# Eight-expert, recurrence, sixteen-expert and attention stages on one core: owner marks in wide operations, tile lists by partition, results by pairs, later groups normalised inside the attention batches

### What does this kernel compute?

```python
x = x + 0.5 * ffn0(layernorm(x))     # 8 experts of 176, top 2, plus a shared expert of 352   stage 0, "f0"
x = x + hgrn(layernorm(x))           # gated linear recurrence over the sequence              stage 1, "h"
x = x + 0.5 * ffn0(layernorm(x))     # the same weights again                                 stage 2, "f0"
x = x + 0.5 * ffn1(layernorm(x))     # 16 experts of 128, top 2, plus a shared expert of 128  stage 3, "f1"
x = x + attention(layernorm(x))      # 4 heads of 64, softmax over the 256 tokens of a row    stage 4, "a"
x = x + 0.5 * ffn1(layernorm(x))     #                                                        stage 5, "f1"

# ffn: scores = sigmoid(x @ gate); two experts by top_k(scores + bias); w = their scores / their sum
# out = sum over the two of w_e * (silu(x @ G_e) * (x @ U_e)) @ W_e  +  (silu(x @ sg) * (x @ su)) @ sd
# attention: q, k, v = x @ W + b; softmax(q k^T / 2) v; then @ Wo + bo
```

### What was edited?

Six things are done. (1) `mark` makes the marks of several token tiles with three wide `tensor_tensor` operations on broadcast operands (the first into an array of its own), where before each token tile had two `tensor_scalar` operations. In f1 the first choice's marks stand before the last two shared hidden products instead of behind them. (2) The tile lists are computed with one routed tile per partition on 8 or 16 columns, where before each partition computed all 39 or 47 tiles on up to 47 x 16 columns; TensorE transposes the two columns into bank 7 and VectorE copies them out. In f0 the transposes and a wait for the copies stand on TensorE ahead of `shared_down(0)`. (3) Results are loaded back in eight pairs of token tiles rather than four groups, and `combine` goes by pairs. (4) The output is stored by pairs. (5) In the combine after the last stage the shared part of the last group is added ahead of the first group's results rather than ahead of the second's. (6) In attention, groups 2 and 3 are combined and their scales computed before the batches, but ScalarE normalises them in batches 0 and 1 and TensorE transposes them, a pair per half step, in batches 1 and 2.

```diff
-                first = y_rows[s["kind"]][0:T, :].rearrange("(g t p) d -> g p t d", g=NG, p=P)
-                second = y_rows[s["kind"]][T:2 * T, :].rearrange("(g t p) d -> g p t d", g=NG, p=P)
-                for g in range(NG):
-                    sp.dma_start(XN[:, g * GT:(g + 1) * GT, :], first[g]).then_inc(s["y_in"][g].sem, 16)
-                    sp.dma_start(Y2[:, g * GT:(g + 1) * GT, :], second[g]).then_inc(s["y_in"][g].sem, 16)
+                first = y_rows[s["kind"]][0:T, :].rearrange("(u t p) d -> u p t d", t=2, p=P)
+                second = y_rows[s["kind"]][T:2 * T, :].rearrange("(u t p) d -> u p t d", t=2, p=P)
+                for u in range(2 * NG):
+                    sp.dma_start(XN[:, 2 * u:2 * u + 2, :], first[u]).then_inc(s["y_in"][u].sem, 16)
+                    sp.dma_start(Y2[:, 2 * u:2 * u + 2, :], second[u]).then_inc(s["y_in"][u].sem, 16)
                 if s["kind"] == "f0" and stages[n + 1]["kind"] == "f1":
                     load_now(sp, "f1_experts")
             last = stages[-1]
-            out_t = out.rearrange("(g t p) d -> g p t d", g=NG, p=P)
-            for g in range(NG):
-                sp.wait_ge(*last["x_new"](GT * (g + 1)))
-                sp.dma_start(out_t[g], X[:, g * GT:(g + 1) * GT, :]).then_inc(out_stored, 16)
-            sp.wait_ge(out_stored, 16 * NG)
+            out_t = out.rearrange("(u t p) d -> u p t d", t=2, p=P)
+            for u in range(2 * NG):
+                sp.wait_ge(*last["x_new"](2 * (u + 1)))
+                sp.dma_start(out_t[u], X[:, 2 * u:2 * u + 2, :]).then_inc(out_stored, 16)
+            sp.wait_ge(out_stored, 16 * 2 * NG)
...
+            def copy_pair(s, g, h, b):
+
+                act.wait_ge(*s["xT_psum"](2 * g + h + 1))
+                at = (GT * g + 2 * h) * P
+                act.activation(XT[:, :, at:at + 2 * P], bank[b][:, :].rearrange("p (k n) -> p k n", k=KD),
+                               ACT.Copy).then_inc(s["xT"].sem, 1)
+
             def copy_pairs(s, g, banks):
-
-                for h in range(2):
-                    act.wait_ge(*s["xT_psum"](2 * g + h + 1))
-                    at = (GT * g + 2 * h) * P
-                    act.activation(XT[:, :, at:at + 2 * P], bank[banks[h]][:, :].rearrange("p (k n) -> p k n", k=KD),
-                                   ACT.Copy).then_inc(s["xT"].sem, 1)
+                copy_pair(s, g, 0, banks[0])
+                copy_pair(s, g, 1, banks[1])
...
+                        if b in (1, 2):
+                            copy_pair(s, b + 1, c, 0)
                         if c == 0 and b + 1 < B:
                             queries(b + 1, 1 - side)
                         if c == 1 and b + 1 < B:
                             keys(b + 1, 1 - side)
                         if back:
                             features(pb, pc, side if c else 1 - side)
-
-                for g in range(NG):
-                    stdev(s, g)
-                    normalise(s, g)
-                    if g == 1:
-                        queries(0, 0)
-                    copy_pairs(s, g, (0, 6))
-                    if g == 1:
-                        keys(0, 0)
+                        if b < 2 and c == 0:
+                            normalise(s, 2 + b)
+
+                stdev(s, 0)
+                normalise(s, 0)
+                copy_pairs(s, 0, (0, 6))
+                stdev(s, 1)
+                queries(0, 0)
+                stdev(s, 2)
+                normalise(s, 1)
+                copy_pairs(s, 1, (0, 6))
+                keys(0, 0)
+                stdev(s, 3)
...
+            def transpose_pair(s, g, h, b):
+
+                for t in (2 * h, 2 * h + 1):
+                    normalised(pe, s, g, t)
+                    for k in range(KD):
+                        at = k * 2 * P + t % 2 * P
+                        last = pe.transpose(bank[b][:, at:at + P], XN[:, GT * g + t, k * P:(k + 1) * P], ident[:, :])
+                last.then_inc(s["xT_psum"].sem, 1)
...
+                def tile_lists():
+
+                    pe.wait_ge(*s["listed"](1))
+                    pe.wait_ge(*s["slotted"](NG))
+                    pe.wait_ge(*s["carried"](NG))
+                    for k in range(2):
+                        last = pe.transpose(bank[7][0:1, (2 + k) * P:(3 + k) * P], f_list[:, k:k + 1], ident[:, :])
+                    last.then_inc(s["list_psum"].sem, 1)
...
+                    tile_lists()
+                    pe.wait_ge(*s["experts"](1))
                     shared_down(0)
                     shared_up(2 * NG + 1)
                     shared_up(2 * NG + 2)
                     shared_down(1)
                 else:
-                    for n in range(NG):
-                        shared_up(n)
+                    shared_up(0)
+                    shared_up(1)
+                    tile_lists()
+                    shared_up(2)
+                    shared_up(3)
...
+                        if b in (1, 2):
+                            pe.wait_ge(*s["xT"](2 * (b + 1) + c))
+                            transpose_pair(s, b + 1, c, 0)
                         if ahead and c == 0:
                             queries(b + 1)
                             values(b + 1, 1 - side)
...
                         if back:
                             features(pb, pc, side if c else 1 - side)
-                for g in range(NG):
-                    if g == 1:
-                        queries(0)
-                    transpose_pairs(s, g, (0, 6))
-                    if g == 1:
-                        keys(0)
-                        values(0, 0)
-                pe.wait_ge(*s["xT"](2 * NG))
+                transpose_pairs(s, 0, (0, 6))
+                queries(0)
+                transpose_pairs(s, 1, (0, 6))
+                keys(0)
+                values(0, 0)
+                pe.wait_ge(*s["xT"](GT))
...
-                if g == 1:
+                late = 0 if s is stages[-1] else 1
+                if g == late:
                     shared_add(s, NG - 1)
                 dve.wait_ge(*s["shared_added"](GT * (g + 1)))
-                dve.wait_ge(*s["y_in"][g](32))
-                for i in range(GT * g, GT * (g + 1)):
-                    dve.scalar_tensor_tensor(X[:, i, :], XN[:, i, :], wts[:, 0, i:i + 1], X[:, i, :],
-                                             ALU.mult, ALU.add).then_inc(s["combined1"].sem, 1)
-                for i in range(GT * g, GT * (g + 1)):
-                    dve.wait_ge(*s["combined1"](i + 1))
-                    dve.scalar_tensor_tensor(X[:, i, :], Y2[:, i, :], wts[:, 1, i:i + 1], X[:, i, :],
-                                             ALU.mult, ALU.add).then_inc(s["x_new"].sem, 1)
+                for u in (2 * g, 2 * g + 1):
+                    dve.wait_ge(*s["y_in"][u](32))
+                    for i in (2 * u, 2 * u + 1):
+                        dve.scalar_tensor_tensor(X[:, i, :], XN[:, i, :], wts[:, 0, i:i + 1], X[:, i, :],
+                                                 ALU.mult, ALU.add).then_inc(s["combined1"].sem, 1)
+                    for i in (2 * u, 2 * u + 1):
+                        dve.wait_ge(*s["combined1"](i + 1))
+                        dve.scalar_tensor_tensor(X[:, i, :], Y2[:, i, :], wts[:, 1, i:i + 1], X[:, i, :],
+                                                 ALU.mult, ALU.add).then_inc(s["x_new"].sem, 1)
...
-                    ge, eidf, first = f_ge[:, 0:NT, 0:E], f_eidf[:, 0:NT], f_first[:, 0:NT]
+                    ge, eid, first = f_ge[:, 0:E], f_list[:, 0:1], f_first
+                    after_tile = tokens[:, 0:1]
                     dve.tensor_copy(f_end[:, 0:E], carry(NG)).then_inc(s["ends"].sem, 1)
                     chain(dve.scalar_tensor_tensor(f_cnt[:, 0:E], carry(NG), float(P - 1), region[:, 0:E], ALU.add, ALU.subtract))
                     chain(dve.tensor_scalar(tiles_i, f_cnt[:, 0:E], 7, None, ALU.arith_shift_right))
                     chain(dve.tensor_copy(tiles_f, tiles_i))
                     chain(dve.tensor_tensor_scan(cum, ones[:, 0:E], tiles_f, 0.0, ALU.mult, ALU.add))
-                    chain(dve.tensor_tensor(ge, iota[:, 0:NT].unsqueeze(2).broadcast_to((P, NT, E)),
-                                            cum.unsqueeze(1).broadcast_to((P, NT, E)), ALU.is_ge))
-                    chain(dve.tensor_reduce(eidf, ge, AX.X, ALU.add))
-                    dve.tensor_scalar(f_eid[:, 0:NT], eidf, float(E - 1), None, ALU.min).then_inc(s["experts"].sem, 1)
-                    chain(dve.tensor_tensor(ge, ge, tiles_f.unsqueeze(1).broadcast_to((P, NT, E)), ALU.mult))
+                    chain(dve.tensor_scalar(ge, cum, after_tile, None, ALU.is_lt))
+                    chain(dve.tensor_reduce(eid, ge, AX.X, ALU.add))
+                    chain(dve.tensor_tensor(ge, ge, tiles_f, ALU.mult))
                     chain(dve.tensor_reduce(first, ge, AX.X, ALU.add))
-                    chain(dve.scalar_tensor_tensor(first, eidf, float(SPACE // P), first, ALU.mult, ALU.subtract))
```

(74 more changed lines are left out.)

### What does the profiler show before the change?

One profiled execution on the slowest core, in us unless ns is written; L12 is line 12 of the kernel. 1 busy time (PEld: TensorE's weight loads), 2 busy tenths in 40 slices (PEclk: granted clock), 3 DMA queues, 4 the chain that ended last, 5 costly groups with the idle time before them and its releaser, 6 DMA issues.

```text
span 926.8 us, 14485 instructions
## 1 busy us (share of the span) xinstructions
PE 780.0 (84%) x3830; PEld 543.3 (59%) x3830; DVE 518.8 (56%) x1929; ACT 411.8 (44%) x1017; POOL 301.0 (32%) x312
## 2 busy tenths in 40 slices
PE   4999999978889999999737899955999953789991
PEld 2457777734464467777513588833777632368880
DVE  3777232468666684223796722465766656672246
ACT  3823433246626513333353365534555556235540
POOL 0570433200001733334067075602100006707550
PEclk9999999979998999999856999976999985799996
DMA  8843332420000353331855354350000002535528
GB/s 289 244 149 109 120 108 74 146 76 1 1 0 23 106 168 98 109 101 58 312 227 184 110 180 155 101 188 0 1 1 1 1 1 86 187 103 173 164 97 272
DMA packets 72476, 104.83 MB, mean 113 GB/s; under 512 B 11175, under 2 KB 60839, under 8 KB 71847
## 3 DMA queue, kind: packets, MB, share of 16 engines
q1 hardware_dynamic: 58006, 64.64, 22.4%
q0 software_dynamic: 14400, 39.34, 12.0%
HBM read 56.23 MB, written 47.71 MB: 112 GB/s over the span
## 4 chain that ended last, share of the span: by engine, by line
PE 75%; DVE 13%; ACT 5%; DMA 2%; issue 2%; SPq 1%; POOL 0%; DVEq 0%; POOLq 0%; ACTq 0%
PE bank L880 18%; PE bank L782 12%; PE bank L901 12%; PE bank L950 5%; PE bank L860 4%; PE bank L795 3%; PE bank L998 3%; PE bank L891 3%; PE bank L750 2%; DVE X L1147 2%; PE bank L1036 2%; DVE X L1151 2%; PE bank L1063 2%; PE bank L1048 2%; PE bank L1021 2%
## 5 line engine op out<-in xcount | busy, mean ns | idle before, releaser
L468 POOL DMA_INDIRECT f_result_rows<-arena x172 | 164.7, 958 | 231.5 <-ACT arena L586 124.5
L468 POOL DMA_INDIRECT slot_rows<-XN,slots x128 | 126.3, 987 | 326.6 <-DVE slots L1251 290.7
L880 PE MATMUL bank<-w,arena 128*128 x688 | 204.3, 419 | 0.6 <-ACT arena L573 0.6
L1414 DVE COPY arena<-bank 88x128 f32<-88x128 f32 (+1 forms) x250 | 65.1, 285 | 212.2 <-PE bank L891 210.7
L880 PEld LDWEIGHTS bank<-w,arena 128*128 128x128 f32 x688 | 130.5, 192 | 31.7 <-issue 1.5
L901 PE MATMUL bank<-w,arena 88*128 (+1 forms) x500 | 137.5, 383 | 0.0
L782 PE MATMUL bank<-XT,f_s 128*128 128x512 f32 (+1 forms) x256 | 124.3, 637 | 4.2 <-DMA f_s<-in_f_s 2.6
L580 ACT ACTIVATE arena<-bank 128x128 f32<-128x128 f32 (+1 forms) x172 | 50.8, 295 | 122.1 <-PE bank L880 122.1
L586 ACT ACTIVATE arena<-bank 128x256 f32<-128x256 f32 x172 | 65.9, 383 | 75.1 <-PE bank L901 74.3
L782 PEld LDWEIGHTS bank<-XT,f_s 128*128 128x128 f32 (+1 forms) x256 | 48.7, 198 | 64.7 <-issue 58.5
L901 PEld LDWEIGHTS bank<-w,arena 88*128 88x128 f32 (+1 forms) x500 | 81.8, 191 | 5.7 <-issue 0.8
(11 more groups left out here) (155 smaller groups left out, 1098.8 us busy)
## 6 DMA issues: line engine op xcount, KB each, us to landing
arena<-slot_rows SPq DMA_DIRECT2D x172, 128.0 KB, 2.2
XN<-f_result_rows SPq DMA_DIRECT2D x16, 512.0 KB, 7.3
Y<-f_result_rows SPq DMA_DIRECT2D x16, 512.0 KB, 8.2
slot_rows<-zeros SPq DMA_DIRECT2D x48, 128.0 KB
w<-in_f_w SPq DMA_DIRECT2D x1, 4096.0 KB, 16.8
w<-in_f_w SPq DMA_DIRECT2D x1, 2816.0 KB
f_result_rows<-arena POOLq DMA_INDIRECT x172, 2.5
X<-in_x SPq DMA_DIRECT2D x4, 512.0 KB, 6.4
```

The lines of the kernel that those rows point to most:

```text
L468: pool.indirect_dma_start(out=dst, out_offset=bass.IndirectOffsetOnAxis(ap=idx, axis=0), in_=src, in_offset=None).then_inc(done.sem, 16)
L880: last = pe.matmul(bank[2 + q % 2][:, 0:2 * m.H], xsT[q % 2][:, k, :], L["w13"][:, k, bass.ds(e, 1), :], start=(k == 0), stop=(k == KD - 1))
L1414: last = dve.tensor_copy(hT[q % 2][0:kp, k, :], bank[4 + q % 2][0:kp, k * P:(k + 1) * P])
```

### What were the times without the change?

| quantity | value |
|---|---|
| time, median of 3 | 926.69 us |
| the profiled execution: time, span | 928.94 us, 926.8 us |
| TensorE busy (share of the span) | 780.0 us (84%) |
| VectorE busy | 518.8 us (56%) |
| ScalarE busy | 411.8 us (44%) |
| GpSimd busy | 301.0 us (32%) |
| chain that ended last, by engine | PE 75%, DVE 13%, ACT 5%, DMA 2%, issue 2% |
| granted TensorE clock, mean | 0.914 |

### What happened to the run time?

Change in run time: +2.0%.

The changed kernel takes 945.3 us (median of 8 runs, 943.4 to 947.37) where the kernel before takes 926.74 (8 runs, 925.66 to 927.74): 2.0% slower, ratio 1.0199 with a 95% interval of 1.0186 to 1.0212. The profiled execution took 944.8 us, with a span of 942.6 against 926.8.

What follows compares the result with a forecast made beforehand. It took the kernel as bound by TensorE nearly everywhere, with gains only where TensorE waits for VectorE. Terms: -7.6 + 4.8 - 8 - 3.5 = -14.3 us, so 912.4; predicted 912.5 us, range 905 to 919.

Steps and rivals of the forecast that it cites:

- way to slower: f0 wait 5 us a stage, ScalarE stalled in attention's batches, wide marks no shorter: about 930 us; chance of slower 0.04.
- The f0 lists: Ahead of shared_down in f0, TensorE waits for the lists' copies: about 2.4 us lost a stage, 4.8 in both.
- The marks in f1: At the routed tiles' start, marks under the shared matmuls let the hidden product come earlier: 3.8 us each, 7.6 in both.
- Attention: Four groups combined back to back start scores 12 us sooner; transposes moved into TensorE-bound batches are paid in full, leaving 8.
- The end: Last combine: pairs bring results 1.5 us earlier, the shared add fills the wait, a smaller last store: 3.5 us won.
- Results by pairs after the f0 stages: After the f0 stages results were not waited for, so loading them by pairs was given no gain.

### Why was the prediction wrong?

The prediction was 912.5 us, 14.3 us faster; the kernel is 18.6 us slower. **The main cause is the address of the three lists that engines load into registers.** The resized arrays ahead of them moved them from multiples of 64 bytes to 12 bytes past one. With 13 unused words ahead of them as its only edit the changed kernel went from 945.3 to 917.67 us; moving only these lists by 12 bytes in the kernel before brought that from 927.48 to 951.67. The step of the prediction that failed is what it left out: it looked only for places where TensorE waits for VectorE or for results, and its sum put the loads of these lists into registers, and with them the stretches of routed tiles in all four expert stages, at nothing, without a reason. Its way to slower did not name them either; it spoke of a longer f0 wait, of ScalarE in the batches and of the marks.

How it costs that much: TensorE loads expert numbers in the middle of each run of routed tiles. The kernel before shows no pause there. Now TensorE pauses 2.8 to 3.0 us each time in the sixteen-expert stages, and the granted clock falls behind each pause (1.00 before the first, 0.67 in the 5 us behind it), so that the four matmuls of an up projection take 1.71 us rather than 0.86. A stretch of 71 us became 79.8, in both stages, and 70.8 again with the lists moved back; the eight-expert stages lost 1.4 us each, with one pause of 1.22. Besides, SyncE, which loads the ends and the first rows before it can fetch any row, needed 4.2 us from the ends to its first fill where it had needed 1.5, and its first row load came 16.4 us after the ends instead of 12.7. The Trainium skill (Runtime: NRT & Kernel Launch, Instruction fetch mechanics) gives a register load about 200 ns for each register, even in bulk; it speaks of loads from HBM, and these lists lie in SBUF. For the lists that are off, the trace is near that: 4.01 us for 16 ends is 251 ns each, and a pause of 3.01 us for 16 expert numbers 188. For the aligned list it is not: SyncE's load of the 16 ends took 1.24 us, 78 ns each. The measurements decide. Why the address matters is not shown by any run, only that it does.

The rest of the prediction, point by point:

- **The f0 lists, predicted to cost 4.8 us in both stages, by a wait of TensorE for the lists' copies.** The mechanism was right, and the wait itself was smaller than the 2.4 us predicted, 1.7 us in the first stage. The size of the whole was not right: the granted clock behind the wait is 0.76, and the 24 matmuls there took 7.14 us rather than 5.19. The traces show 4.3 to 4.4 us a stage, 8.7 in all; with the old f0 lists put back in the aligned kernel 6.2 us came back in the times.
- **The marks in f1, predicted to win 7.6 us.** With the lists aligned the starts of the routed tiles in the two f1 stages gained 7.4 us. The wait that was priced was there: the 3.24 us of TensorE ahead of the first routed tiles is gone. That the sum came out so near is luck all the same: 3.8 us were forecast in each stage, and 1.5 came in the first and 5.9 in the second. In the first the last of GpSimd's scatters ran beside the wide marks and took 4.53 us instead of 0.96, which kept the rows back. The reason given, that the place under the shared matmuls does it, is also only one of two: with the wide marks behind the shared products the starts gained 8.0, with narrow marks in the new place 8.6, and neither kernel's time (918.0 and 916.48 us) can be told from 917.67. In the changed kernel itself none of this could be seen, since SyncE's loads held up the row transposes: they came 18.7 us after the ends instead of 15.0, and the starts lost 0.6 us.
- **Attention, predicted to win 12 us in the opening and give 4.2 back in the batches.** From the last routed product to the first scores it won 13.2 us, and the batches with what follows them grew by 4.1. The sizes are right. The reason for the second is not, and its size is luck: the four pairs of transposes that moved were priced at 1.05 us each, about what they took in the opening of the kernel before (2.07 us for two pairs, at a mean granted clock of 0.70), and took 0.60 each in the batches. TensorE's busy time in the batches grew by 1 us only (101.8 to 102.8), the less because the first 19.4 us of them now ran at a granted clock of 1.00 rather than 0.85, the kernel before first, then the changed one:

```profile
645.30:664.70 19.40, 18.91 (x96) 14.00 (x96) 14.57 (x33) 10.80 (x34) 7.95 (x4) 0.85 0.00 1
651.10:670.50 19.40, 19.13 (x122) 14.71 (x122) 13.08 (x37) 14.79 (x45) 0.00 (x1) 1.00 0.00 1
```

  Its idle time grew by 3 us. That coincides with GpSimd's addition of the output bias to X, which begins at 670.50 us, when the last group is normalised. In the timeline of the changed kernel:

```profile
670.50 9.38 POOL L489 TENSOR_TENSOR X<-X,a_bo 128x1024 f32<-128x1024 f32 x4 [49.36 <-ACT XN L506]
...
674.17 3.51 DVE L1567 TENSOR_SCALAR arena<-arena 128x256 f32<-128x256 f32 x2
...
680.35 0.66 PE L1070 MATMUL bank<-ident,arena 128*128 128x128 f32 x4 [1.96 <-DVE arena L1567]
```

  Two VectorE operations that take 0.62 us together elsewhere take 3.51 beside it, the next two 2.51, and TensorE waits 1.96 us for them. The Trainium skill (SBUF — State Buffer, "SBUF: two separate sides") says that VectorE, in some of its operations, and GpSimd share a pair of ports that one of them holds for a whole instruction while the other waits; these lines agree, but no run took the addition away. Before, it began at 644.00 us, ahead of the first scores at 645.3, and slowed VectorE as well, two of the same operations to 2.60 us, but in those batches TensorE never waited for VectorE, where it now does for 1.3 and 2.0 us. That the later place of the addition is the cause was read from these lines and not tried.
- **The end, predicted to win 3.5 us.** It won 3.1.
- **Results by pairs after the f0 stages, predicted to win nothing.** From the last product of the second f0 stage to the ends of the next stage it is 59.2 us before and 59.1 after.

So without the misplaced lists the sum would have been near, in part by the luck named above: the aligned kernel is 9.8 us below the kernel before on its chip where 14.3 were worked out, and the f0 lists, which the traces show to cost 8.7 us rather than 4.8, are 3.9 us of the difference.

### What carries over to other kernels?

When arrays are carved from one arena by running offsets, a change in the size of one moves all behind it. Work out the new addresses whenever an engine loads registers from them (indices, counts, dynamic offsets), and round such arrays up: 13 words of padding were worth 27.6 us in a 945 us kernel, and moving the lists off in the other kernel cost 24.2. In the trace the mark of it is idle time ended by "issue" just behind a group of register loads, and loads of SyncE's that stand in the chain for microseconds. Price a wait put on TensorE with the matmuls behind it at the lower clock: here 1.7 to 2.0 us of waiting cost 3.8 to 4.4, while a pause of 1.22 us left the matmuls behind it at full speed.

### What did the runs show of the hardware that was not expected?

- Register loads of 16 words took 4.0 us (SyncE, ends), and loads of 16 and 15 showed as pauses of 3.0 and 2.8 us (TensorE, expert numbers), when the list began 12 bytes past a multiple of 64. With the list on a multiple of 64, or 32 bytes past one, TensorE's pauses disappeared, and SyncE had its first fill out 1.5 us after the ends were written; on a multiple of 64 its load of the 16 ends took 1.24 us.
- No other cost of the address was seen in the routed tiles. In the changed kernel the row buffers, transposed inputs and shared hidden buffers also began 12 bytes past a multiple of 64, and its f1 stretches from owner matmuls to last product took 79.8 us, where the kernel before with only the lists moved took 79.7 and 79.5.
- A GpSimd scatter (indirect DMA of 128 rows) that takes 0.96 us took 4.53 and 4.84 us where VectorE's wide `tensor_tensor` operations of 0.92, 2.27 and 0.93 us ran beside it, in three kernels; beside `tensor_scalar` operations of 0.23 to 0.35 us it took 0.99.
